# Cross attention on eight cores: both entries' transposes in one group behind P5, entry 0's exponentials ahead of ScalarE's copy of u3

**Trace summary.** The page is one execution under the profiler, slowest core; times in us unless marked ns, Lnnn a source line. Parts: engine busy times, 40 slices in busy tenths (PEclk is TensorE's granted clock), DMA queues, the critical chain, the costliest instruction groups (busy, mean ns, idle before and its releaser), DMA issues.

```text
span 53.4 us, 763 instructions; the slowest of 8 cores (52.4 to 53.4 us)
## 1 busy us (share of the span) xinstructions
PE 49.4 (93%) x272; PEld 42.8 (80%) x272; DVE 36.3 (68%) x59; ACT 28.1 (53%) x51; POOL 17.6 (33%) x18
## 2 busy tenths in 40 slices
PE   4999799988999999999999999999999999999910
PEld 3799488847878888888889988889999999888900
DVE  0300769109998989803999999999920769996830
ACT  4500514077829996007899995925918597400000
POOL 4000000000000000547999384183999079100000
PEclk9999999999999999999999999999999999999999
DMA  0389896999999898999200000000000000002764
GB/s 0 71 313 273 193 279 193 272 320 377 307 328 288 328 301 146 126 317 377 113 0 0 0 0 0 6 0 0 0 0 12 0 0 0 0 0 107 285 243 150
DMA packets 2579, 7.65 MB, mean 143 GB/s; under 512 B 400, under 2 KB 656, under 8 KB 2448
## 3 DMA queue, kind: packets, MB, share of 16 engines
q1 hardware_dynamic: 2576, 7.61, 48.0%
HBM read 6.56 MB, written 1.05 MB: 142 GB/s over the span
## 4 chain that ended last, share of the span: by engine, by line
PE 73%; DMA 18%; ACT 2%; SPq 1%; DVE 1%; issue 1%; DVEq 0%
PE bank L461 19%; DMA xq_raw<-in_xT_Wq_dram 18%; PE bank L470 7%; PE bank L405 7%; PE bank L404 7%; PE bank L406 7%; PE bank L448 5%; PE bank L447 5%; PE bank L444 5%; PE bank L472 4%; PE bank L426 2%; ACT xq_hi L191 2%; PE bank L432 2%; PE bank L429 2%; PE bank L480 2%; SPq L135 1%
## 5 line engine op out<-in xcount | busy, mean ns | idle before, releaser
L282 DVE TENSOR_TENSOR xq_lo<-xq_raw,xq_hi 128x512 fp32r<-128x512 f32 (+2 forms) x14 | 11.6, 859 | 2.7 <-ACT xq_hi L191 2.5
L191 ACT CAST xq_hi<-xq_raw 128x512 fp32r<-128x512 f32 (+2 forms) x14 | 8.1, 619 | 7.9 <-DMA xq_raw<-in_xT_Wq_dram 7.9
L157 POOL TENSOR_TENSOR xq_raw<-xq_raw,ck_raw 128x512 f32<-128x512 f32 x1 | 1.3, 1287 | 20.5 <-DVE xq_raw L317 20.5
L470 PE MATMUL bank<-k_both,q_hi 128*128 128x512 f32 x16 | 5.7, 399 | 0.0
L282 DVE TENSOR_TENSOR ck_lo<-ck_raw,ck_hi 128x1024 fp32r<-128x1024 f32 x4 | 4.8, 1224 | 0.4 <-ACT ck_hi L191 0.4
L191 ACT CAST ck_hi<-ck_raw 128x1024 fp32r<-128x1024 f32 x4 | 4.1, 1050 | 1.2 <-DMA ck_raw<-in_cT_Wk_dram 1.2
L448 PE MATMUL bank<-ck_hi,ck_lo 128*128 128x512 f32 x12 | 4.7, 390 | 0.0
L447 PE MATMUL bank<-ck_lo,ck_hi 128*128 128x512 f32 x12 | 4.7, 390 | 0.0
L472 PE MATMUL bank<-k_both,q_lo 128*128 128x256 f32 x16 | 4.5, 281 | 0.0
L163 POOL TENSOR_TENSOR x_bv<-x_rows,bv_rows 128x512 f32<-128x512 f32 x3 | 4.3, 1438 | 0.0
L426 PE MATMUL bank<-xq_hi 128*128 128x512 f32 x12 | 3.4, 408 | 0.7 <-DVE xq_hi L296 0.4
(11 more groups left out here) (90 smaller groups left out, 132.5 us busy)
## 6 DMA issues: line engine op xcount, KB each, us to landing
xq_raw<-in_xT_Wq_dram SPq DMA_DIRECT2D x4, 512.0 KB, 8.0
ck_raw<-in_cT_Wk_dram SPq DMA_DIRECT2D x4, 512.0 KB, 11.9
wv_raw<-in_Wv_dram SPq DMA_DIRECT2D x1, 1024.0 KB, 18.0
x_rows<-in_x_dram SPq DMA_DIRECT2D x1, 1024.0 KB, 19.7
out_dram<-out_rows SPq DMA_DIRECT2D x3, 256.0 KB, 2.1
bv_rows<-in_bv_dram SPq DMA_DIRECT2D x1, 256.0 KB, 17.7
out_dram<-out_rows SPq DMA_DIRECT2D x2, 128.0 KB, 2.0
bqk_col<-in_bqk_dram SPq DMA_DIRECT2D x1, 4.0 KB, 9.8
```

The lines of the kernel that those rows point to most:

```text
L191: nc.scalar.copy(hi, raw).then_inc(done, 1)
L282: nc.vector.tensor_tensor(lo, raw, hi.bitcast(F32), ALU.subtract).then_inc(done, 1)
L470: nc.tensor.matmul(s_bank[k][:, :], q_hi[:, c, cols(k)], k_both[:, :, c, keys], start=c == 0, stop=False, skip_group_check=True)
```

**Timings so far.**

| what | value |
|---|---|
| time, median of 3 | 54.89 us (54.72 to 55.09) |
| the profiled execution's own time | 55.0 us |
| its span on the slowest core | 53.4 us (cores 52.4 to 53.4) |
| TensorE matmul busy | 49.4 us, 93% of the span |
| VectorE busy | 36.3 us, 68% |
| ScalarE busy | 28.1 us, 53% |
| GpSimd busy | 17.6 us, 33% |
| TensorE's share of the chain that ended last | 73% (DMA 18%, ScalarE 2%, VectorE 1%) |
| granted TensorE clock, mean of a core | 0.995 to 1.0 |

**Task.**

```python
Q = jnp.einsum('bqd,de->bqe', x, Wq) + bq
K = jnp.einsum('bkd,de->bke', ctx, Wk) + bk
V = jnp.einsum('bkd,de->bke', ctx, Wv) + bv
attn = jax.nn.softmax(jnp.einsum('bqe,bke->bqk', Q, K), axis=-1)
out = jnp.einsum('bqk,bke->bqe', attn, V) + x
# x, ctx: (16, 256, 512) float32; Wq, Wk, Wv: (512, 512); bq, bk, bv: (512,)
```

**Modification.** ScalarE takes the exponentials of entry 0 before it waits for P7 and copies u3, and takes the high part of entry 1's transposed probabilities before that of v22 and that of entry 0's before that of v21. VectorE takes the low part of entry 0's transposed probabilities before that of v21. TensorE does the transposes of entry 0 right behind those of entry 1, ahead of P4.

```diff
--- before.py
+++ after.py
@@ -262,16 +262,16 @@
             nc.scalar.copy(u2, halves(u_bank)).then_inc(u2_copied, 1)
             exponentials(2)
             exponentials(3)
+            exponentials(0)
+            exponentials(1)
             act.wait_ge(p7_done, 1)
             nc.scalar.copy(u3, halves(u_bank)).then_inc(u3_copied, 1)
-            exponentials(0)
-            exponentials(1)
+            probs_hi(1)
             act.wait_ge(v22_done, 1)
             hi_of(v_hi_of[1][1], v22_raw, v22_hi_done)
-            probs_hi(1)
+            probs_hi(0)
             act.wait_ge(p4_done, 1)
             hi_of(v_hi_of[1][0], halves(u_bank), v21_hi_done)
-            probs_hi(0)
             act.wait_ge(p2_done, 1)
             hi_of(v_hi_of[0][0], halves(p1_bank), v11_hi_done)
             act.wait_ge(v12_done, 1)
@@ -380,9 +380,9 @@
             dve.wait_ge(rows_loaded, 16)
             nc.vector.tensor_tensor(x_bv[:, 0, :], x_rows[:, 0, :], bv_rows[:, :], ALU.add).then_inc(x_bv_done[0], 1)
             probs_lo(1)
+            probs_lo(0)
             dve.wait_ge(v21_hi_done, 1)
             lo_of(v_lo_of[1][0], halves(u_bank), v_hi_of[1][0], v21_lo_done)
-            probs_lo(0)
             dve.wait_ge(p3_done, 1)
             dve.wait_ge(u2_copied, 1)
             add_to(v12_raw, p53_bank, u2, v12_done)
@@ -503,10 +503,10 @@
             block_product(p53_bank, sum_hi[S1], sum_lo[S1], sum_hi[T1], sum_lo[T1], True).then_inc(p5_done, 1)
             pe.wait_ge(ident_done, 1)
             transposes(1)
+            transposes(0)
             pe.wait_ge(u3_copied, 1)
             pe.wait_ge(sum_lo_done[T4], 1)
             block_product(u_bank, c_hi[1][1], c_lo[1][1], sum_hi[T4], sum_lo[T4], False).then_inc(p4_done, 1)
-            transposes(0)
             pe.wait_ge(sum_lo_done[S4], 1)
             pe.wait_ge(w22_lo_done, 1)
             pe.wait_ge(v22_done, 1)
```

**Forecast.** The prediction took TensorE to bound the kernel where the change acts. A saved switch of minus 0.09 us plus 0.2 us of new wait and exposed weight load gave about plus 0.1 us: 54.97 us, range 54.65 to 55.3 us.

**After the run.** New time over old: 1.0077, so slower.

| | before | after |
|---|---|---|
| time, median of 22 runs each | 54.80 us | 55.33 us |
| ratio of after to before, 95% interval | | 1.0077 [1.0049, 1.0104] |
| the profiled execution's own time, its span | 55.0 us, 53.4 us | 55.45 us, 54.0 us |
| spans of the eight cores | 52.4 to 53.4 us | 53.0 to 54.0 us |
| from P5's end to the last output product's end, all cores | 9.28 to 9.30 us | 9.58 to 9.61 us |

What follows compares the result with a forecast made beforehand.

Steps and rivals of the forecast that it cites:

- TensorE bounds this part, only its own work or a new wait counts: From last score product to last output product the chain stays on TensorE; freeing another engine gains nothing.
- The exponentials fit into ScalarE's wait for P7 and cost nothing: Ahead of ScalarE's copy of u3: entry 0's exponentials need about 1 us, fit into 1.31 us of waiting, cost nothing.
- One of two switches between transposes and products goes: minus 0.09 us: TensorE's transposes: 0.35 us to the next product's start against 0.44 us on the chain; 0.09 us read as switching forms.
- P4 ends later, its cover shrinks to P3, and v21 comes too late for the first output product: P4 ends 0.35 us later, about 43.85 us; v21 ready near 45.23 us, first output otherwise due about 45.12 us.
- A wait of about 0.1 us and an exposed weight load of about 0.1 us, together 0.2 us: TensorE ahead of the first output product: new wait of about 0.1 us, exposed weight load of about 0.1 us behind it.
- the last semaphore: Final handover before the first output product, added without a figure to v21's conversion chain of about 1.37 us.
- The sum, plus 0.1 us: 54.97 us: Whole kernel: minus 0.09 plus 0.2, about plus 0.1 us or 0.2%; predicted 54.97 us.
- Within 1%: Whole kernel's time changes by no more than 1% either way; chance 0.88.
- The strongest other side: the wait doesn't open and the saved switch gives 54.75 us: ScalarE and VectorE keep up, no wait opens at the first output, saved switch remains: 54.75 us; no separate chance given.

**Why the prediction had the mechanism right and the cost too small.**

The main cause of the slowdown is a new wait of TensorE for the low part of v21, the last operand of the first output product. v21 is the quarter of the value matrix that product P4 completes; ScalarE takes its rounded high part and VectorE then the rest, the low part. With both groups of transposes ahead of P4, P4 ends later, and only P3, a block product of 1.44 us, is left to cover these two steps. From P4's end to the weight load of the first output product they need 1.47 us, handovers included (44.07 to 45.54 us, core 3). TensorE's other work covered 1.59 us before (43.50 to 45.09 us, core 6) and covers 1.16 us after (44.07 to 45.23 us), 0.31 us too little. That costs about 0.30 us on every core, from P5's end to the last output product's end (9.59 against 9.29 us). With the first output piece done in two column halves, so that products that need v22 alone cover the wait, the changed kernel had a stretch of 9.37 to 9.38 us, and the kernel before with the same halves 9.36 to 9.38 us. With the low part of v21 made 0.46 us later still by one more addition ahead of it on VectorE, the stretch grew by 0.46 us.

- *TensorE bounds this part, only its own work or a new wait counts.* Right. VectorE's and ScalarE's orders changed and mattered only through the one operand for which TensorE waited.
- *The exponentials fit into ScalarE's wait for P7 and cost nothing.* Right. ScalarE had 1.31 us of idle time there, ahead of its copy of u3, and has 0.32 us left; with this part of the change alone the ratio was 1.0001 [0.9965, 1.0037] and the stretch 9.29 us.
- *One of two switches between transposes and products goes: minus 0.09 us.* Wrong. Eight transposes in one group took 0.87 us on the chain, two groups of four 0.44 us each, and from P5's end to P3's end it was 3.75 us after and 3.74 us before. The prediction took the 0.35 us between the start of the first transpose and the start of the next product as the cost of four transposes and the rest of 0.44 us as a switch. But four more transposes in the same group moved the next product's start by 0.44 us (0.79 instead of 0.35 us between starts): the first product behind a group starts early and holds up the second, which follows after 0.20 us where the pitch is 0.12 us. The 0.09 us is the transposes' own time, only recorded later. The page *TensorE: Matmul & The Clock Gate* of the Trainium skill (Part 4: PE-mode transpose) has about 275 ns for a bfloat16 transpose within a kernel; the trace agrees for a float32 one, whose recorded length is 272 ns before and 273 ns after (medians of eight). But transposes overlap, and in a running stream one costs 0.109 us (0.87 / 8).
- *P4 ends later, its cover shrinks to P3, and v21 comes too late for the first output product.* Right in mechanism, and it is the whole cost in the stretch. P4 ends about 0.44 us later (0.87 instead of 0.44 us of transposes ahead of it), not 0.35 us. The forecast had the first output product due 0.09 us too early as well, by the switch that it took for saved, so the two slips cancelled in the wait.
- *A wait of about 0.1 us and an exposed weight load of about 0.1 us, together 0.2 us.* Too small: 0.31 us. The weights of the first output product were due at 45.23 us, one pitch of 0.12 us behind P3's last weight load; v21's low part ended at 45.42 us, 0.19 us later, and the forecast's wait and weight load together are about that. From P4's end to v21's low part the forecast had 1.37 us, where its own rows add up to 1.35 us (0.04 + 0.59 + 0.03 + 0.69), and 1.35 us it was (44.07 to 45.42). What was mis-sized is the last handover: the forecast gave each 0.03 us and left "the last semaphore" without a price, and from VectorE's end to the weight load it took 0.12 us (45.54 minus 45.42). The forecast's 0.2 us and these 0.12 us make the measured 0.31 us to within 0.01 us. The page *TensorE: Matmul & The Clock Gate* of the Trainium skill (Step-by-step: what each phase is for) says that weight loads are pulled ahead of running matmuls; the trace agrees for the kernel before, where this load began while P3's last product ran, and shows after the change that a load behind an unmet wait isn't, so the wait is to be counted from when the weights were due.
- *The sum, plus 0.1 us: 54.97 us.* On the chain plus 0.30 us, all of it the wait. Both wrong terms, the saving of 0.09 us and the handover at nothing, made the forecast too low. "Within 1%" came true and the direction too, but the cost was a third of the chain's; the median of all runs, 55.33 us, stands 0.03 us beyond the upper end of the range (54.65 to 55.3 us). Nor do the forecast's totals follow to the last digit from 54.89 us: plus 0.11 gives 55.00 us, and minus 0.09 gives 54.80 us, not 54.75. The measured time says 0.42 us (0.27 to 0.57 us). The chain's 0.30 us lies inside. Behind the stretch both kernels take 0.57 or 0.58 us, and ahead of it the moved exponentials alone gave a ratio of 1.0001 [0.9965, 1.0037]. Whether a further 0.1 us is lost outside this stretch stays open: a second comparison of the same two kernels gave 1.0101 [1.004, 1.0162], which is too wide to tell.
- *The strongest other side: the wait doesn't open and the saved switch gives 54.75 us.* Neither half held. Where the wait was kept from opening, with the group of eight behind P4 and v21 converted ahead of the probabilities, the stretch came back to 9.28 to 9.29 us and no further, at a ratio of 1.0022 [0.9991, 1.0054].

**What to carry to other kernels.**

On a saturated TensorE, small products between two dependent large ones are cover for the engines that convert the first one's result: before moving them, add up the conversion chain from the product's end to the weight load of its first user, every handover included, and compare it with what is left in between. Start-to-start distances at the edge of a group don't show a cost of switching; a group's length on the chain, or its edge one product further, does. Where an operand is late, products that don't need it can go first: here this took 0.21 us out of a 0.30 us loss, and the rest was the price of the smaller products (0.08 us in the kernel before).

**What the runs showed of the hardware.**

- The handover of a semaphore isn't one figure. ScalarE started 0.04 us behind P4's modelled end and VectorE 0.03 us behind ScalarE, but TensorE's weight load started 0.12 us behind VectorE (45.42 to 45.54 us in the changed kernel), and 0.11 us on core 4 with v21 made later (45.43 to 45.54 us).
- Float32 transposes of 128x128 in a stream cost 0.109 us each, in groups of four and of eight alike. After eight of them and after the new wait the granted clock stayed at 1.0, the upper of the two levels (41.6 to 42.4 us and 45.5 to 47 us, changed kernel, core 3).
- Two column halves of six 256-column products cost 0.08 us more than six of 512 columns (9.36 to 9.38 us with them in the kernel before, against 9.28 to 9.30 us), where the pitches of 0.12 and 0.23 us say 0.06 us.
